# Second batch's expert sums at earlier places among the last contractions, first batch's product gathers one tile sooner

### Which function is being tuned?

```python
x_addr = x_flat @ P_w.T
dw1 = _route_dense(x_addr @ U1.T, 3, TAU)      # softmax over the 3 best of 12
dw2 = _route_dense(x_addr @ U2.T, 3, TAU)
dw3 = _route_dense(x_addr @ U3.T, 3, TAU)
h = _apply_mixture(x_flat, dw1, W1)            # sum_e dw[:, e] * (x @ W1[e].T), 256 -> 1024
h = gelu(h)
y = _apply_mixture(h, dw2, W2)                 # 1024 -> 256
y = y + dw3 @ b2
```

### Which lines change?

The sums of the second batch get a list of places of their own, 2, 5, 7, 9, 11, 13, 16 and 18, where they stood at 8, 10, 12, 14, 16, 18, 20 and 22. In the first loop GpSimd issues a sum's three gathers at its place `n == sum_at(u) + 2` instead of `+ 3`. In the second loop GpSimd's line with `+ 3` is unchanged.

```diff
                     SUMS_AT, RESULTS_AT = (31, 33, 36, 38, 41, 43, 46, 48), TB + 11
+                    LATER_SUMS_AT = (2, 5, 7, 9, 11, 13, 16, 18)
 
                     def sum_at(u):
-                        return SUMS_AT[u] if u < NT else NT + 2 * (u % NT)
+                        return SUMS_AT[u] if u < NT else LATER_SUMS_AT[u - NT]
...
                                 for u in range(NT):
-                                    if n == sum_at(u) + 3:
+                                    if n == sum_at(u) + 2:
                                         if u == 0:
                                             all_products(0)
                                         for k in range(TOP):
```

### What did one profiled run look like?

How to read it: one execution, slowest core, us unless ns; L and a number is a source line. 1 busy time by engine, 2 the same in 40 slices (tenths; PEclk the granted TensorE clock), 3 DMA queues, 4 the chain that set the end, 5 groups by cost and what they waited for, 6 DMA issues and landing times. The chain is left out here.

```text
span 1086.0 us, 19815 instructions
## 1 busy us (share of the span) xinstructions
PE 1027.6 (95%) x6540; PEld 747.0 (69%) x6540; DVE 634.2 (58%) x1436; ACT 413.5 (38%) x808; POOL 283.6 (26%) x313
## 2 busy tenths in 40 slices
PE   7999989999899999999978999998999999899996
PEld 3788854598899888688865444443347787677784
DVE  3998857777444444566786888665411366634513
ACT  0566644433111222366663355554443222122230
POOL 1221110000011100201103222255523577554431
PEclk8999999999999999999998999999999999999998
DMA  8000050000499200470001444489999999784634
GB/s 233 2 1 0 1 179 13 0 2 1 132 344 349 71 1 0 169 310 2 11 30 60 151 170 171 170 291 344 325 356 403 400 347 323 249 262 146 219 121 170
DMA packets 72174, 177.25 MB, mean 163 GB/s; under 512 B 10717, under 2 KB 31183, under 8 KB 70556
## 3 DMA queue, kind: packets, MB, share of 16 engines
q1 hardware_dynamic: 47474, 102.09, 25.7%
q0 software_dynamic: 20896, 69.75, 19.1%
q10 hardware_dynamic: 3722, 4.33, 1.2%
HBM read 126.06 MB, written 47.97 MB: 160 GB/s over the span
## 5 line engine op out<-in xcount | busy, mean ns | idle before, releaser
L2312 PE MATMUL f_psH<-W,ctxT 128*128 (+2 forms) x216 | 102.2, 618 | 6.1 <-ACT f_stage L2429 3.4
L2411 ACT ACTIVATE shared<-f_psH 128x512 f32<-128x512 f32 x108 | 63.0, 597 | 114.0 <-PE f_psH L2312 82.7
L2361 PE MATMUL f_psT<-W,sel 128*64 (+2 forms) x432 | 98.5, 381 | 2.7 <-ACT sel L2436 1.4
L2312 PE MATMUL f_psH<-W,f_xTk 128*128 (+2 forms) x216 | 97.8, 596 | 2.6 <-DVE f_stage L2507 2.0
L2361 PE MATMUL f_psT<-W,f_xg 128*128 (+1 forms) x432 | 97.9, 380 | 1.2 <-issue 1.2
L2655 DVE COPY shared<-f_psT 128x256 f32<-128x256 f32 x54 | 22.7, 421 | 125.1 <-PE f_psT L2361 98.4
L2361 PEld LDWEIGHTS f_psT<-W,f_xg 128*128 128x128 f32 (+1 forms) x432 | 79.4, 189 | 11.9 <-issue 1.7
L2123 POOL DMA_INDIRECT f_xg<-xn_d,f_toks x54 | 56.0, 1037 | 117.6 <-PE f_psT L2288 109.4
L2361 PEld LDWEIGHTS f_psT<-W,sel 128*64 128x64 f32 (+2 forms) x432 | 63.0, 151 | 27.5 <-issue 5.8
L2123 POOL DMA_INDIRECT f_temps<-h_d,f_toks x54 | 53.0, 981 | 95.8 <-PE f_psH L2340 70.4
L2312 PEld LDWEIGHTS f_psH<-W,ctxT 128*128 128x128 f32 (+2 forms) x216 | 34.5, 170 | 53.4 <-issue 53.4
(11 more groups left out here) (359 smaller groups left out, 2206.4 us busy)
## 6 DMA issues: line engine op xcount, KB each, us to landing
p_d<-shared SPq DMA_DIRECT2D x54, 512.0 KB, 3.3
W<-in_f_W1T SPq DMA_DIRECT2D x12, 1024.0 KB, 16.5
W<-in_f_W2T SPq DMA_DIRECT2D x12, 1024.0 KB, 10.8
m_wg<-in_m_Wg SPq DMA_DIRECT2D x16, 512.0 KB, 4.3
m_wu<-in_m_Wu SPq DMA_DIRECT2D x16, 512.0 KB, 5.7
m_wd<-in_m_Wd SPq DMA_DIRECT2D x16, 512.0 KB, 6.3
h_d<-a_W SPq DMA_DIRECT2D x16, 512.0 KB, 6.1
f_g<-p_d SPq DMA_DIRECT2D x8, 384.0 KB, 6.3
```

Of the source, the lines that this page charges most:

```text
L2312: mm = pe.matmul(psH[at, n % 2, c, :], xTk[n % 2][:, k, at], weights, start=k == 0, stop=k == KD - 1)
L2361: mm = pe.matmul(psT[at, n % 2, 0:D], hT[n % 2][:, k, at], weights, start=k == 0, stop=k == KH - 1)
L2411: act.activation(po[:, n % 2, c * HH:(c + 1) * HH], psH[:, n % 2, c, :], ACT.Copy).then_inc(po_ready, 1)
```

### What were the times without the change?

| | us |
|---|---|
| median of 3 runs | 1087.49 (1086.2 to 1087.58) |
| profiled execution | 1087.82, span 1086.0 |
| TensorE busy | 1027.6 (95%) |
| VectorE busy | 634.2 (58%) |
| ScalarE busy | 413.5 (38%) |
| GpSimd busy | 283.6 (26%) |

### Did it help?

New time over old: 1.0094, so slower.

The changed kernel takes 1097.42 us (median of 10 runs, 1094.36 to 1100.91) against 1087.53 us for the kernel before on the same chip: ratio 1.0094, 95% interval 1.0075 to 1.0114. It is slower by about 10 us.

A forecast was written before the change was run, and what follows sets the result against it. Prediction: DMA engines, mostly loading the second weight matrix, are the limit beside TensorE from the last product tile to the first contractions. 16 - 4 - 1 = +11 us gives 1098 us, range 1089 to 1109.

The forecast's parts named there:

- the step that was to make the loss: Second batch, place 7: VectorE waits for the first sum's store, issued behind all W2 loads; TensorE stands about 16 us.
- gain at the turn of the batches: Turn of the batches: sums end at place 18 and no longer hold it up, winning TensorE's 4.1 us idle.
- the DMA engines are the limit beside TensorE there: Last product tile to first contractions: at 850 to 860 us TensorE and the DMA engines, at 415 GB/s, are both busy.
- a stop of about 16 us near place 8: After place 8, evicted at 862.2 us, TensorE needs VectorE, free at about 878 us; 8 to 9 us without contention.
- on whom the extra traffic falls: Up to nine 0.5 MB gathers compete with W2: 10.8 us, 7 charged, so weights land at 868 instead of 861 us.
- what holds VectorE: Place 7, evicted at 857.1 us: third sum reuses the first's buffer; weights 868, store 6.1, sum 3.4 us.
- the way to TensorE: TensorE can finish place 8, then needs VectorE for the next bias sums, so it stands for about 16 us.
- the first batch's sooner gathers: First loop, 730 to 810 us: gathers one tile sooner win 1 us of 7.4 us idle, DMA engines being 93% busy.
- +16, -4 and -1 us: Forecast terms: TensorE's stop near place 8, gain at the turn of the batches, first batch's sooner gathers; sum +11 us.

### Why was the prediction right in size and wrong in its mechanism?

The forecast was 1098 us, slower, with a range of 1089 to 1109 us; the kernel took 1097.42 us. The total was right; the step that was to make the loss was not, and the runs put another mechanism in its place. The gain at the turn of the batches was less than half of what was forecast.

**The main cause.** The sums of the second batch at places 2 and 5 need product gathers just while the second weight matrix is loading. Those for place 2 cannot be issued before 823 us, when the last product tile is stored, and their sum is due at 831.9 us. All of GpSimd's indirect transfers share one DMA queue, and beside the weight loads that queue gets 30% of the DMA time, 3 MB in 24 us, which the hidden rows and the results already filled. Moving six more gathers of 0.5 MB into this stretch moved no more bytes (2.93 against 3.04 MB) and made the transfers on the queue late: hidden rows took 19.7 in place of 9.9 us, the last gather for place 2 took 14.9 us and those for place 5 21.5 to 22.4 us. VectorE waited for gathers, TensorE waited 8.6 us for VectorE's bias additions and ran at a lower granted clock around it; the lag at place 9 was 13.3 us. With half of the weight bytes left out the changed kernel took 1087.79 us, 0.9985 of the kernel before, and the same cut in the kernel before gave 0.9972. With only the first of these sums moved, to place 2, the kernel took 1098.55 us.

Not all of it is the crowded queue. The last gather for place 2 was issued at 825.73 us and VectorE, by the steps of its sum, would have taken it at about 833.9 us. In the kernel before a product gather beside the weight loads took 10.4 to 10.7 us; at that pace it would have landed at 836.4 us, 2.5 us late, in place of 840.6 us, 6.7 us late. That is an estimate from these two traces. With half of the weight bytes left out the first wait was still 3.4 us.

**Right: that the DMA engines are the limit beside TensorE there, and where the loss falls.** At 850 to 860 us they moved 415 GB/s before and 414 GB/s after. I had forecast a stop of about 16 us near place 8; the lag had grown to 13.3 us by place 9 and 15.3 us by place 23.

**Wrong: on whom the extra traffic falls.** I charged 7 us of it to the weight loads, which were to land at 868 us. They were hardly slowed: 11.0 us to landing against 10.8 us, and the first sum's store, which follows them, was issued at 858.67 us. Nearly the whole burden fell on GpSimd's queue. The weight loads are another queue, with 70% of the DMA time in both kernels.

**Wrong: what holds VectorE.** The forecast put the first two sums, at places 2 and 5, at nothing: it never asked whether their gathers would have landed, and these two sums made both stops. The step that it had instead was that the third sum, at place 7, must wait for the store of the first, which SyncE issues only behind all weight loads. The rule is in the program, but it never bit. The first two sums had made place 7 so late that its sum began at 870.77 us, right behind its eviction, while the store issued at 858.67 us had landed 6.8 us on. And the kernel in which only the first sum was moved, where no buffer comes round before place 12, lost as much. That the forecast 16 us came out as 15.1 us between places 1 and 9 is luck: these are 8.6 us of stops for the first two sums, 4.7 us of lower clock behind them, and 1.7 us of lower clock in the first contraction, which came before the first of these sums was due and stood as well in a kernel that had none of them at an early place.

**Right, with a share of luck: the way to TensorE.** I said that TensorE stands because it needs VectorE for the next bias sums. The trace shows just that, 8.6 us in two waits, though for earlier sums. But it is not the only way: with the bias additions moved to places 10 to 17 TensorE stopped 6.20 us for late hidden rows in its place, and the kernel took 1111.81 us. So the late transfers on the queue, and not the bias matmuls alone, hold TensorE up.

**Left out: the clock.** After its first stop a turn of hidden rows (the transpose that puts them in place) took 1.97 us where it takes 1.09 us in the kernel before, and after the second a contraction took 5.40 us in place of 3.62 us; the granted clock was 0.87 of full speed from 820 to 850 us and 0.83 from 860 to 870 us. Together the work right behind the two stops took 4.7 us longer than in the kernel before. The Trainium skill, page "TensorE: Matmul & The Clock Gate", section "What's actually happening", says that TensorE's clock is either 1.2 or 2.4 GHz and that activity releases the lower one; the nearly doubled turn (1.97 against 1.09 us) agrees with it. Of the second stop the trace shows the slow stretch a little later: the turn right behind it took its usual 1.09 us, and only the contraction after it was slow.

**Too large: the gain at the turn of the batches.** I gave it 4 us, all of TensorE's idle time between 918 and 945 us in the kernel before. Only 1.7 us of that was the wait for hidden rows at the turn, and it is gone. The other 2.4 us were two stops inside contractions of mixed tiles (tiles with rows of several experts), and the changed kernel has 2.4 us of such stops as well, 2.0 us of them at 911 us. So the lag grew by 2.0 us before place 23 and fell by 4.3 us from there to place 27: the gain is about 2 us.

**Uncertain: the first batch's sooner gathers.** I gave them 1 us; alone they made the kernel 0.9971 of before (0.9949 to 0.9994), which is about 3 us and may be anything from 0.7 to 5.5 us. TensorE's busy time in the 120 us from 690 to 810 us was 115.30 us in place of 112.62 us, but kernels with the same first loop differed there by up to 2.6 us. In the full change this gain is not visible beside its error: the later sums alone gave 1.0088 and both together 1.0094.

The sum as it came out, by lags in the two traces: -1.8 us up to the first contraction, +15.1 us to place 9, +2.0 us to place 23, -4.3 us at the turn, +0.5 us after it, 11.5 us at the end. Beside the forecast of +16, -4 and -1 us, the loss up to place 9 was smaller by about 1 us and the gain at the turn by about 2 us, and the total came near all the same.

### What carries over to other kernels?

When the DMA engines are full, look at the queues one by one: a transfer moved into such a stretch delays what shares its queue, and here the big loads on another queue hardly felt it (11.0 against 10.8 us). Before moving work to an earlier place, compare the bytes its queue moves there with the bytes it is asked for; if it is already full, as here, the move pushes its other transfers back, and the engine that stops may be one that the moved work does not touch. Ask also when the first of these transfers can be issued at all: here it was 8 us before its sum was due. Compare places and not windows of time when one kernel lags behind the other: an idle stretch that has left a window may have moved and not gone. A total that comes out right proves little: the run that moved one sum alone was what told the predicted wait from the real one.

### What did the runs show of the hardware that was not expected?

- The split of the DMA time between two full queues hardly moved with what was asked of them: 70.2 and 31.4% before, 70.9 and 30.3% after, though one of them was asked for six gathers more. With weight loads of half the bytes it went to 43.4 and 54.8%, at 1085 and 1415 packets; whether the lighter queue always had work then was not looked at.
- Between 815 and 950 us of the changed kernel an indirect gather of 0.5 MB landed in 5.0 us at best and in 22.4 us at worst, by what stood before it in its queue and beside it on the engines.
- The first contraction, behind two idle stretches of TensorE of 1.1 to 2.1 and 1.4 us, took 3.72 us in three of eight traces, 5.29 to 5.40 us in four and 6.71 us in one, with the same TensorE instructions ahead of it. The kernel before took 3.72 us and the same kernel with half of the weight bytes left out 5.40 us; the changed kernel took 5.40 us and its counterpart with half of them left out 3.72 us. So neither the early sums nor the weight loads set it, and what did stays open.
